# Two graph layers on one core: diagonal blocks joined by a predicated copy, head sums moved to ScalarE and GpSimd, more split buffers, new orders

## The chip, the cores and the metric

The kernel runs on one core of one Trainium2 chip. Its engines are TensorE (PE), VectorE (DVE), ScalarE (ACT), GpSimd (POOL) and SyncE (SP), which here issues all DMAs. The metric is the device time of one execution in microseconds, lower is better. The kernel before took 2216.48 us, the median of 3 runs (2215.21 to 2219.09).

## The reference

16 graphs of 512 nodes with 384 features each pass a tree-shaped graph layer (two sublayers) and then one of masked attention with 12 heads of 32 features. Each is added to its input and normalised over the features. `_layer_norm` is the mean and the deviation over the features with two learned rows; `_split_heads` makes (heads, nodes, 32).

```python
for l in range(2):
    m_left = jnp.einsum('bsh,oh->bso', h, W_left[l])
    m_right = jnp.einsum('bsh,oh->bso', h, W_right[l])
    u_left = jnp.einsum('bih,bjh->bij', h, m_left) / temper
    u_right = jnp.einsum('bih,bjh->bij', h, m_right) / temper
    u = u_left * adj_tri + u_left * diag_mask + u_right * jnp.swapaxes(adj_tri, 1, 2)
    delta_exp_u = jnp.exp(u) * adj
    attention = delta_exp_u / (jnp.sum(delta_exp_u, axis=2, keepdims=True) + 1e-10)
    h_lin = jnp.einsum('bsh,oh->bso', h, W_lin[l]) + b_lin[l]
    ctx = jnp.matmul(attention, h_lin)
    h = jax.nn.relu(_layer_norm(ctx, ln_a[l], ln_b[l]))
...
q, k, v = (_split_heads(x @ W + b) for W, b in ((Wq, bq), (Wk, bk), (Wv, bv)))
scores = jnp.einsum('bhqd,bhkd->bhqk', q, k) / jnp.sqrt(32) + beta * adj[:, None]
scores = jnp.where(adj[:, None] > 0, scores, -9e15)
out = jnp.einsum('bhqk,bhkd->bhqd', jax.nn.softmax(scores, axis=-1), v)
```

Here `adj_tri` is the upper triangle of the adjacency without the diagonal. So the exponents come from the left product above and on the diagonal, and from the right product below it. The kernel holds them transposed, a row j being 128 nodes of the second index: the blocks left of block j come from the left product, those right of it from the right one, and the block on the diagonal from both.

## The kernel before, in words

**Precision.** Most products are made of two halves: a value is split into a float16 high part (ScalarE) and the float16 rest (VectorE), and `split_product` (L643) adds three matmuls for each of the three blocks of features. The context rows do the same with 32-bit parts.

**Steps.** A sublayer of a graph has these steps, each of which fills one PSUM bank of the three `work` banks: `W` (the left or right product with the weights, 6), `lin` (4), `u` (the exponents, 4 rows j; two banks each, the left product in one, the right in the next), `ctx` (4), `T` (transposes, 3), and then `q`, `k`, `v` for three groups of 4 heads. `FILL` numbers the fills in TensorE's order; fill f goes to bank f % 3, and `bank_free` makes TensorE wait until the bank's fill before has been emptied. VectorE's `exponents` (L983) makes a row of exponents in four operations: left blocks (L997, not for j = 0), left half of the diagonal block (L999, into `diag_part`), right blocks with the diagonal one (L1002), and the add of the two halves (L1005). The masks of the halves, `edge_diag` and `edge`, are cut by GpSimd in `select` (L1184). ScalarE then takes the exponential (L840), GpSimd multiplies by the adjacency (L1220), ScalarE makes the high part `e_hi` (L845) and GpSimd or VectorE the low part.

**Attention.** It works in units, one head of 128 queries: 48 a graph, 768 in all. Unit s goes to bank s % 4 of `scores`. TensorE multiplies (`qk`, L765), VectorE masks and takes the maximum (`max`, L1084), ScalarE takes the exponential (`exp`, L899) and the high split (`hi`, L906), VectorE the low split (`lo`, L1090) into one of three buffers `p_split`, SyncE turns it over by a DMA transpose (L610) into one of four `pT`, and TensorE multiplies with the values (`pv`, L779 and L781, eight matmuls) into the bank `heads_out`. So `qk` of unit s waits for `lo` of unit s − 4, `hi` of unit s for the transpose of unit s − 3. After each four units VectorE adds the two halves of the four heads (`reduce`, L1099) and inverts their sums (L1101); the next `pv` waits for that; GpSimd scales (L1248) and adds to the rows (L1254). The operands of `qk` lie in `q_stack` and `k_stack`, which hold all 12 heads; they are loaded from DRAM by group (`get`).

**Order.** The program runs in turns. In turn n, graph n − 1 has its attention, graph n its second sublayer, graph n + 1 its first. Each engine's instructions stand in an order written out by hand in `ORDERS`: a string for each engine and kind of turn, in which "K2 F1" takes two steps from stream K and one from stream F. F is qk, max and exp; K is pv, hi, lo and the transposes; A and B are the two sublayers, G all of them on TensorE; M is the head sums, Q the projections, N the last normalisation. Each engine executes its order without skipping. 'turn' serves turns 1 to 14, 'drain' turn 15, 'last' turn 16.

## Time and profile before

| | us |
|---|---|
| median of 3 runs | 2216.48 |
| the profiled execution | 2214.64 |
| its span | 2212.7 |

| engine | busy us | share | instructions |
|---|---|---|---|
| TensorE, matmuls | 1951.0 | 88% | 16608 |
| VectorE | 1871.9 | 85% | 4590 |
| ScalarE | 1584.3 | 72% | 2842 |
| GpSimd | 1158.3 | 52% | 1433 |
| DMA queue 1 | | 79.3% of 16 engines | 942624 packets |

Busy time is the time in which at least one instruction of the engine runs. TensorE's matmuls overlap: the next starts long before the last one's end, so a busy TensorE need not be at its peak. The clock granted to TensorE was 0.948 of full speed on average. In a group of instructions, the figure after the bar is their summed busy time and the mean of one; the next is the engine's idle time just before them, with what ended it.

### The profile page before, as it was taken

The page shows a single profiled execution, that of the slowest core. Times are in us where ns is not written, and L with a number is a line of the kernel's source. Part 1 is how long each engine was busy: PE and PEld are TensorE (multiplying, and loading weights), DVE is VectorE, ACT ScalarE, POOL GpSimd, SP SyncE. Part 2 cuts the span into 40 slices and gives each one's busy share as a digit, 9 for nine tenths or more (in the row PEclk, how much of TensorE's full clock was granted, in tenths as well). Part 3 has the DMA queues.
Part 4 walks back from the last instruction along what each step waited for, and adds up shares of the span by engine and source line. Part 5 has one row for each costly group of instructions (what it writes and reads, how often), then busy time and mean ns, then how long its engine had stood idle before and what let it go on. Part 6 is the DMA issues. An engine that isn't in the chain of part 4 may idle for free. (4 is left out here: it accounts for less than half of the span.)

```text
span 2212.7 us, 47657 instructions
## 1 busy us (share of the span) xinstructions
PE 1951.0 (88%) x16608; PEld 1247.1 (56%) x16608; DVE 1871.9 (85%) x4590; ACT 1584.3 (72%) x2842; POOL 1158.3 (52%) x1433
## 2 busy tenths in 40 slices
PE   6899899898989989898998989899898999989654
PEld 4566466565656656565665655556565555656332
DVE  4357989889898988989888898888989898988877
ACT  4347777877777787777768777686877777777665
POOL 4463555656455555645556465465646545554421
PEclk9899999999999999999999999999999999999665
DMA  5207898987878888787887888788887987977997
GB/s 192 65 21 167 142 183 170 179 179 153 184 144 190 173 178 182 147 184 148 181 178 160 186 148 192 146 184 173 164 186 154 187 155 173 174 161 156 176 180 146
DMA packets 942863, 361.80 MB, mean 164 GB/s; under 512 B 823968, under 2 KB 917920, under 8 KB 942624
## 3 DMA queue, kind: packets, MB, share of 16 engines
q1 hardware_dynamic: 942624, 358.77, 79.3%
q8 instruction: 131, 2.15, 0.4%
q14 instruction: 108, 0.88, 0.1%
HBM read 119.54 MB, written 37.75 MB: 71 GB/s over the span
## 5 line engine op out<-in xcount | busy, mean ns | idle before, releaser
L899 ACT ACTIVATE scores<-scores,neg_max 128x512 f32<-128x512 f32 x768 | 505.1, 667 | 230.2 <-DVE neg_max L1084 227.6
L1090 DVE SCALAR_TENSOR_TENSOR p_split<-scores,p_split 128x512 f16<-128x512 f32 x768 | 514.1, 680 | 78.5 <-ACT p_split L906 77.5
L1084 DVE CUSTOM_DVE_ANT_0 scores<-scores,bias 128x512 f32<-128x512 f32 x768 | 522.6, 697 | 46.1 <-PE scores L765 42.0
L906 ACT ACTIVATE p_split<-scores 128x512 f16<-128x512 f32 x768 | 452.8, 602 | 71.2 <-DMA pT<-p_split 68.0
L765 PE MATMUL scores<-k_stack,q_stack 96*128 96x512 f16 x768 | 278.0, 401 | 133.6 <-DVE p_split L1090 132.3
L779 PE MATMUL heads_out<-v_sb,pT 128*128 128x66 f16 x3072 | 265.4, 195 | 44.8 <-DMA pT<-p_split 30.1
L779 PEld LDWEIGHTS heads_out<-v_sb,pT 128*128 128x128 f16 x3072 | 222.3, 100 | 107.9 <-DMA pT<-p_split 42.0
L781 PE MATMUL heads_out<-v_sb,pT 128*128 128x34 f16 x3072 | 254.9, 182 | 0.0
L781 PEld LDWEIGHTS heads_out<-v_sb,pT 128*128 128x128 f16 x3072 | 206.1, 98 | 50.5 <-issue 6.0
L1248 POOL TENSOR_TENSOR heads<-heads,inv_sum 128x128 f32<-128x128 f32 x192 | 77.0, 401 | 275.9 <-DVE inv_sum L1101 275.8
L1220 POOL TENSOR_TENSOR erow<-erow,adjT_sb 128x512 f32<-128x512 f32 x128 | 163.7, 1279 | 70.4 <-ACT erow L840 70.4
L713 PE MATMUL work<-hl_hi,e_hi 128*128 128x386 f32 x512 | 186.9, 365 | 11.0 <-POOL e_lo L1210 10.9
L765 PEld LDWEIGHTS scores<-k_stack,q_stack 96*128 96x128 f16 x768 | 69.7, 98 | 210.2 <-DVE p_split L1090 162.2
L1215 POOL TENSOR_TENSOR hl_lo<-lin_rows,hl_hi 128x384 fp32r<-128x384 f32 x128 | 119.4, 933 | 127.0 <-ACT hl_hi L835 125.3
L1210 POOL TENSOR_TENSOR e_lo<-erow,e_hi 128x512 fp32r<-128x512 f32 x96 | 122.8, 1279 | 104.2 <-ACT e_hi L845 103.0
L962 DVE TENSOR_TENSOR hw_lo<-work,hw_hi 128x512 f16<-128x512 f32 x192 | 130.0, 684 | 55.3 <-ACT hw_hi L823 53.3
L714 PE MATMUL work<-hl_lo,e_hi 128*128 128x384 f32 x512 | 174.1, 340 | 0.0
L715 PE MATMUL work<-hl_hi,e_lo 128*128 128x386 f32 x512 | 174.0, 340 | 0.0
L823 ACT CAST hw_hi<-work 128x512 f16<-128x512 f32 x192 | 112.2, 585 | 62.1 <-PE work L650 61.0
L1205 POOL TENSOR_TENSOR bias<-bias,masked 128x512 f32<-128x512 f32 x64 | 81.3, 1271 | 125.0 <-ACT bias L910 125.0
L650 PE MATMUL work<-xb_hi,w_hi 128*128 128x512 f16 x288 | 110.5, 384 | 24.9 <-DVE xb_lo L1067 24.9
L1199 POOL TENSOR_SCALAR masked<-bias 128x512 f32<-128x512 f32 x64 | 123.4, 1929 | 9.6 <-DMA bias<-in_adj 4.3
(126 smaller groups left out, 5606.6 us busy)
## 6 DMA issues: line engine op xcount, KB each, us to landing
qk_dram<-qk_split SPq DMA_DIRECT2D x96, 256.0 KB, 2.8
q_stack<-qk_dram SPq DMA_DIRECT2D x144, 128.0 KB, 2.8
k_stack<-qk_dram SPq DMA_DIRECT2D x144, 128.0 KB, 3.1
adjT_sb<-in_adjT SPq DMA_DIRECT2D x64, 256.0 KB, 3.0
bias<-in_adj SPq DMA_DIRECT2D x64, 256.0 KB, 3.2
xT_stage<-in_xT SPq DMA_DIRECT2D x48, 256.0 KB, 3.6
rows<-in_x SPq DMA_DIRECT2D x16, 768.0 KB, 5.0
pT<-p_split SPq DMA_TRANSPOSE x768, 3.3
```

Of the source, the lines that this page charges most:

```text
L713: nc.tensor.matmul(work[b][:, 0:FEAT + 2], e_hi[:, j, cols], hl_hi[:, j, :], start=(j == 0), stop=False)
L714: nc.tensor.matmul(work[b][:, 0:FEAT], e_hi[:, j, cols], hl_lo[:, j, :], start=False, stop=False)
L715: last = nc.tensor.matmul(work[b][:, 0:FEAT + 2], e_lo[:, j, cols], hl_hi[:, j, :], start=False, stop=(j == NB - 1))
L765: nc.tensor.matmul(scores[s % SCORES][:, :], q_stack[0:3 * HD, h, i * P:(i + 1) * P], k_stack[0:3 * HD, h, :], start=True, stop=True).then ...
L779: nc.tensor.matmul(heads_out[:, cols], pT[:, s % TURNED, j, :], v_sb[:, j, h, :], start=(j == 0), stop=False)
L781: last = nc.tensor.matmul(heads_out[:, high], pT[:, s % TURNED, NB + j, :], v_sb[:, j, h, HD:], start=False, stop=(j == NB - 1))
L899: nc.scalar.activation(scores[s % SCORES][:, :], scores[s % SCORES][:, :], ACT.Exp, bias=neg_max[:, s % UNITS:s % UNITS + 1], scale=-1.0). ...
L906: nc.scalar.mul(p_split[:, s % SPLITS, 0, :], scores[s % SCORES][:, :], P_SCALE).then_inc(p_hi_done, 1)
L962: nc.vector.tensor_sub(hw_lo[:, side, m, :], work[b][:, :], hw_hi[:, side, m, :]).then_inc(emptied[b], 1)
L1084: nc.vector.tensor_tensor_reduce(out=scores[s % SCORES][:, :], in0=scores[s % SCORES][:, :], in1=bias[:, i, :], scale=-1.0 / SCORE_SCALE, ...
L1090: nc.vector.scalar_tensor_tensor(out=p_split[:, s % SPLITS, 1, :], in0=scores[s % SCORES][:, :], scalar=P_SCALE, in1=p_split[:, s % SPLITS ...
L1220: nc.gpsimd.tensor_mul(erow[:, r % E_ROWS, :], erow[:, r % E_ROWS, :], adjT_sb[:, j, :]).then_inc(e_done, 1)
```

## The change

1. The row of exponents gets two fills of another kind. `D` is the left product of the diagonal block alone, 128 columns; `u` is the rest in one bank: left product up to the block, right product from it on. VectorE copies the left half of the diagonal block over the right one inside PSUM, under a triangular mask `below` (`diagonal`), and then makes the whole row in one operation. GpSimd joins the two masks of the block in `edge`.
2. ScalarE copies the four heads and their sums from `heads_out` to `sums`; VectorE keeps the inversion, GpSimd adds the halves.
3. `p_split` has six buffers in place of three and `pT` five in place of four. `q_stack` and `k_stack` hold two groups of heads in place of three. The weights at the start are staged in `p_split` and `pT`, where the stacks served before.
4. All orders are new.

In these rows of VectorE's order a name with a number is a buffer, `scores0` to `scores3` and `work0` to `work2`. Before, around the rows j = 1 and 2 of exponents in graph 8's second sublayer:

```order
L1099 TENSOR_REDUCE heads<-heads_out 128x128
L1101 RECIPROCAL inv_sum<-heads_out 128x4
L1084 ISA scores3,neg_max<-scores3,bias 128x512
L1084 ISA neg_max 128x1
L997 SCALAR_TENSOR_TENSOR erow<-work1,edge 128x128
L999 SCALAR_TENSOR_TENSOR diag_part<-work1,edge_diag 128x128
L1002 SCALAR_TENSOR_TENSOR erow<-work2,edge 128x384
L1005 TENSOR_TENSOR erow<-erow,diag_part 128x128
L1090 SCALAR_TENSOR_TENSOR p_split<-scores2,p_split 128x512
L1090 SCALAR_TENSOR_TENSOR p_split<-scores3,p_split 128x512
```

The same place now:

```order
L1134 RECIPROCAL inv_sum<-sums 128x4
L1020 SCALAR_TENSOR_TENSOR lin_rows<-work0,b_lin_rows 128x384
L1126 SCALAR_TENSOR_TENSOR p_split<-scores3,p_split 128x512
L1029 COPY_PREDICATED work2<-below,work1 128x128
L1120 ISA scores1,neg_max<-scores1,bias 128x512
L1120 ISA neg_max 128x1
L1041 SCALAR_TENSOR_TENSOR erow<-work2,edge 128x512
L1120 ISA scores2,neg_max<-scores2,bias 128x512
L1120 ISA neg_max 128x1
L1126 SCALAR_TENSOR_TENSOR p_split<-scores0,p_split 128x512
```

The reduction is gone, the four operations of a row have become two, and a masking stands between the two. On TensorE, the end of the left product of row j = 2 and the start of the right one, before:

```order
L650 MATMUL work0<-hw_hi,xb_hi 128x384
L650 MATMUL work0<-hw_lo,xb_hi 128x384
L650 MATMUL work0<-hw_hi,xb_lo 128x384
L650 MATMUL work1<-hw_hi,xb_hi 128x256
L650 MATMUL work1<-hw_lo,xb_hi 128x256
```

The same row now, from the last matmuls of the diagonal block to the blocks left of it (the nine matmuls of the right product, also 128x256, follow in the same bank):

```order
L671 MATMUL work0<-hw_hi,xb_hi 128x128
L671 MATMUL work0<-hw_lo,xb_hi 128x128
L671 MATMUL work0<-hw_hi,xb_lo 128x128
L671 MATMUL work1<-hw_hi,xb_hi 128x256
L671 MATMUL work1<-hw_lo,xb_hi 128x256
```

The left product's 384 columns are cut into 128 in one bank and 256 in the next, which the right product now shares. ScalarE's order around one of its new copies of the head sums:

```order
L949 ACTIVATE bias<-bias,beta_col 128x512
L938 ACTIVATE p_split<-scores1 128x512
L944 COPY sums<-heads_out 128x264
L938 ACTIVATE p_split<-scores2 128x512
L929 ACTIVATE scores3<-scores3,neg_max 128x512
```

The copy stands between two high splits, and an exponential is behind it.

```diff
-SPLITS, TURNED = 3, 4
+SPLITS, TURNED = 6, 5
+STACKS = 2
...
         'turn': (
-            "K3 G1 K1 F2 G1 F1 K2 G1 F2 G3 K1 G1 F1 G1 K1 F1 G1 K2 G1 F1 K1 F1 K1 G2 F1 K1 F2 K1 G2 F1 K2 G2 "
...
+            "K2 F1 K1 F1 K1 G2 F2 G1 K1 F1 K1 G1 F1 G1 F1 K1 G1 F2 K1 G2 K1 F2 G1 K2 F1 K1 F1 G2 F1 K1 F1 K2 "
...
         for step in tensor_steps(n):
-            fills[step], f = f, f + (2 if step[0] == "u" else 1)
+            if step[0] == "u":
+                fills[("D",) + step[1:]], f = f, f + 1
+            fills[step], f = f, f + 1
...
             def get(a, m, side):
 
-                if a == 0 and m == 0:
-                    sp.wait_ge(weight_lo, 9)
-                sp.wait_ge(put_done[side], 16 * (KB * a + m + 1))
-                if a:
-                    sp.wait_ge(qk_done, UNITS * (a - 1) + PER_GROUP * (m + 1))
+                t = KB * a + m
+                sp.wait_ge(put_done[side], 16 * (t + 1))
+                need(sp, qk_done, PER_GROUP * (t - STACKS + 1))
...
             def u(g, l, j):
-                f = FILL[("u", g, l, j)]
+                f, b, q = fill(("u", g, l, j))
+                diag, d, q = fill(("D", g, l, j))
...
+                bank_free(diag)
+                product(LEFT, work[d][:, 0:P], nodes).then_inc(work_ready, 1)
+                bank_free(f)
+                if j:
+                    product(LEFT, work[b][:, 0:j * P], slice(0, j * P))
+                product(RIGHT, work[b][:, j * P:], slice(j * P, NODES)).then_inc(work_ready, 1)
...
             def pv(s):
...
                 if c == 0:
-                    need(pe, reduced, s // GROUP)
+                    need(pe, summed, s // GROUP)
...
+            def sums_of_heads(r):
+
+                act.wait_ge(pv_done, GROUP * (r + 1))
+                need(act, merged, r - 1)
+                nc.scalar.copy(sums[:, r % 2, :, :].rearrange("p h c -> p (h c)"),
+                               heads_out[:, 0:GROUP * V_COLS]).then_inc(summed, 1)
...
+            def diagonal(g, l, j):
+
+                b, d = fill(("u", g, l, j))[1], fill(("D", g, l, j))[1]
+                if g == 0 and l == 0 and j == 0:
+                    dve.wait_ge(pool_consts, 2)
+                wait_fill(dve, ("u", g, l, j))
+                nc.vector.copy_predicated(work[b][:, j * P:(j + 1) * P], below[:, :].bitcast(I32),
+                                          work[d][:, 0:P]).then_inc(emptied[d], 1)
+
             def exponents(g, l, j):
...
-                wait_fill(dve, step)
-                if j:
-                    nc.vector.scalar_tensor_tensor(out=erow[:, e, 0:j * P], in0=work[left][:, 0:j * P], scalar=c,
-                                                   in1=edge[:, j, 0:j * P], op0=ALU.mult, op1=ALU.mult)
-                nc.vector.scalar_tensor_tensor(out=diag_part[:, :], in0=work[left][:, j * P:(j + 1) * P], scalar=c,
-                                               in1=edge_diag[:, j, :], op0=ALU.mult, op1=ALU.mult).then_inc(emptied[left], 1)
-                wait_fill(dve, step, 1)
-                nc.vector.scalar_tensor_tensor(out=erow[:, e, j * P:], in0=work[right][:, j * P:], scalar=c,
-                                               in1=edge[:, j, j * P:], op0=ALU.mult, op1=ALU.mult).then_inc(emptied[right], 1)
-                wait_emptied(dve, step, 1)
-                nc.vector.tensor_add(erow[:, e, j * P:(j + 1) * P], erow[:, e, j * P:(j + 1) * P],
-                                     diag_part[:, :]).then_inc(z_done, 1)
+                wait_emptied(dve, ("D", g, l, j))
+                nc.vector.scalar_tensor_tensor(out=erow[:, r % E_ROWS, :], in0=work[b][:, :], scalar=1.0 / (W_SCALE * TEMPER),
+                                               in1=edge[:, j, :], op0=ALU.mult, op1=ALU.mult).then_inc(emptied[b], 1)
...
-            def reduce(r):
-
-                dve.wait_ge(pv_done, GROUP * (r + 1))
+            def invert(r):
+
+                dve.wait_ge(summed, r + 1)
                 need(dve, merged, r - 1)
-                sums = heads_out[:, 0:GROUP * V_COLS].rearrange("p (h c) -> p h c", c=V_COLS)
-                nc.vector.tensor_reduce(heads[:, r % 2, :, :], sums[:, :, 0:2 * HD].rearrange("p h (e d) -> p h d e", e=2),
-                                        axis=AX.X, op=ALU.add)
-                nc.vector.reciprocal(inv_sum[:, r % 2, :], sums[:, :, 2 * HD]).then_inc(reduced, 1)
+                nc.vector.reciprocal(inv_sum[:, r % 2, :], sums[:, r % 2, :, 2 * HD]).then_inc(inverted, 1)
...
-                nc.gpsimd.affine_select(out=edge_diag[:, j, :], in_=adjT_sb[:, j, cols], compare_op=ALU.is_ge,
+                need(pool, selected, g * NB + j)
+                nc.gpsimd.affine_select(out=upper[:, :], in_=adjT_sb[:, j, cols], compare_op=ALU.is_ge,
                                         fill=0.0, base=0, pattern=[[-1, P]], channel_multiplier=1)
                 nc.gpsimd.affine_select(out=edge[:, j, cols], in_=edge[:, j, cols], compare_op=ALU.is_gt,
-                                        fill=0.0, base=0, pattern=[[1, P]], channel_multiplier=-1).then_inc(selected, 1)
+                                        fill=0.0, base=0, pattern=[[1, P]], channel_multiplier=-1).then_inc(diag_cut, 1)
+                pool.wait_ge(diag_cut, g * NB + j + 1)
+                nc.gpsimd.tensor_add(edge[:, j, cols], edge[:, j, cols], upper[:, :]).then_inc(selected, 1)
...
-                pool.wait_ge(reduced, r + 1)
+                pool.wait_ge(summed, r + 1)
+                nc.gpsimd.tensor_add(heads[:, r % 2, :, :], sums[:, r % 2, :, 0:HD], sums[:, r % 2, :, HD:2 * HD]).then_inc(heads_added, 1)
+                pool.wait_ge(heads_added, r + 1)
+                pool.wait_ge(inverted, r + 1)
```

## Rows read from the trace of the kernel before

**Rows 1.** The page, busy us, share of the span and instructions by engine:

```profile
PE 1951.0 (88%) x16608; PEld 1247.1 (56%) x16608; DVE 1871.9 (85%) x4590; ACT 1584.3 (72%) x2842; POOL 1158.3 (52%) x1433
```

**Rows 2.** Stretches: length; busy of PE, PEld, DVE, ACT, POOL; clock; DMA share; GB/s:

```profile
304.00:1993.00 1689.00, 1550.18 (x13482) 999.88 (x13481) 1501.26 (x3719) 1270.32 (x2297) 932.47 (x1154) 0.98 0.84 170
1993.00:2111.00 118.00, 89.79 (x831) 56.49 (x829) 99.49 (x246) 80.65 (x143) 52.52 (x66) 0.83 0.88 169
2111.00:2198.00 87.00, 47.46 (x457) 24.68 (x455) 71.31 (x179) 56.90 (x98) 17.64 (x35) 0.57 0.87 165
```

**Rows 3.** Waits in 304 to 1993 us: us in total, times, longest:

```profile
PE scores L765 <- DVE p_split L1090: 80.1, 79, 2.3
PE work L650 <- DVE xb_lo L1067: 21.0, 24, 1.3
PE heads_out L779 <- DVE inv_sum L1101: 9.8, 13, 0.8
PE heads_out L779 <- DMA pT<-p_split: 6.2, 12, 1.4
PE work L650 <- DVE diag_part L999: 4.5, 14, 0.4
...
ACT p_split L906 <- DMA pT<-p_split: 38.1, 52, 1.9
```

**Rows 4.** Timeline, 1043 to 1050 us: start, us, instruction [idle before, its releaser]:

```profile
1044.48 1.27 POOL L1220 TENSOR_TENSOR erow<-erow,adjT_sb 128x512 f32<-128x512 f32 x1
1044.56 1.34 DVE L1005 TENSOR_TENSOR erow<-erow,diag_part 128x128 f32<-128x128 f32 x1
...
1047.67 0.41 DVE L1099 TENSOR_REDUCE heads<-heads_out 128x128 f32<-128x256 f32 x1
...
1048.01 0.16 DVE L1101 RECIPROCAL inv_sum<-heads_out 128x4 f32<-128x4 f32 x1
...
1048.81 0.39 PE L765 MATMUL scores<-k_stack,q_stack 96*128 96x512 f16 x1 [1.43 <-DVE p_split L1090]
```

**Rows 5.** Groups of VectorE by line; the 128x512 row of L1002 by shape:

```profile
L1099 DVE TENSOR_REDUCE heads<-heads_out 128x128 f32<-128x256 f32 x192 | 79.8, 415 | 5.9 <-PE heads_out L781 5.5
L1101 DVE RECIPROCAL inv_sum<-heads_out 128x4 f32<-128x4 f32 x192 | 32.8, 171 | 0.0
L997 DVE SCALAR_TENSOR_TENSOR erow<-work,edge 128x128 f32<-128x128 f32 (+2 forms) x96 | 39.5, 411 | 5.1 <-PE work L650 5.1
L999 DVE SCALAR_TENSOR_TENSOR diag_part<-work,edge_diag 128x128 f32<-128x128 f32 x128 | 35.6, 278 | 0.0
L1002 DVE SCALAR_TENSOR_TENSOR erow<-work,edge 128x512 f32<-128x512 f32 (+3 forms) x128 | 61.6, 481 | 24.5 <-PE work L650 24.2
L1005 DVE TENSOR_TENSOR erow<-erow,diag_part 128x128 f32<-128x128 f32 x128 | 55.4, 433 | 4.4
...
L1002 DVE SCALAR_TENSOR_TENSOR erow<-work,edge 128x512 f32<-128x512 f32 x32 | 21.9, 686 | 14.5 <-PE work L650 14.5
```

**Rows 6.** Groups of ScalarE and GpSimd by line:

```profile
L853 ACT COPY nat<-work 128x386 f32<-128x386 f32 x128 | 63.3, 494 | 63.9 <-PE work L715 62.7
L1248 POOL TENSOR_TENSOR heads<-heads,inv_sum 128x128 f32<-128x128 f32 x192 | 77.0, 401 | 275.9 <-DVE inv_sum L1101 275.8
```

**Rows 7.** TensorE's timeline, matmuls of 512 columns and of 128:

```profile
1009.24 0.38 PE L650 MATMUL work<-xa_hi,w_hi 128*128 128x512 f16 x1
...
1009.67 0.38 PE L650 MATMUL work<-xa_hi,w_lo 128*128 128x512 f16 x1
...
1071.31 0.22 PE L650 MATMUL work<-w_hi,xc_hi 128*128 128x128 f16 x1
...
1071.42 0.22 PE L650 MATMUL work<-w_hi,xc_lo 128*128 128x128 f16 x1
```

**Rows 8.** Last stage: timeline of ScalarE, and the transposes' issue ns min/median/max in 2111 to 2198:

```profile
2142.20 0.60 ACT L906 ACTIVATE p_split<-scores 128x512 f16<-128x512 f32 x1 [1.61 <-DMA pT<-p_split]
...
L610 SPq DMA_TRANSPOSE pT<-p_split x46: 1231/1242/1905, 2113.0 to 2196.0; - x46
```

More of the change, by code:

```diff
@@ L13 @@
 F16 = mybir.dt.float16
+I32 = mybir.dt.int32
 P = 128
@@ L124, in layer_chain @@
     steps = []
-    for step in layer_fills(g, l):
+    for step in with_diagonals(layer_fills(g, l)) if engine == VECTOR else layer_fills(g, l):
         steps.append(step)
@@ L175, in streams @@
     puts += [("put", one, m, side) for m in (0, 1) for side in (LEFT, RIGHT)] if exists(one) else []
-    gets = [("get",) + put[1:] for put in puts]
+    gets = [("get", late, m, side) for m in (1, 2) for side in (LEFT, RIGHT)] if exists(late) else []
+    gets += [("get", one, 0, side) for side in (LEFT, RIGHT)] if exists(one) else []
     if n < 0:
@@ L391, in graph_layers @@
         edge = sb("edge", [P, NB, NODES], F32)
-        edge_diag = sb("edge_diag", [P, NB, P], F32)
-        diag_part = sb("diag_part", [P, P], F32)
+        upper = sb("upper", [P, P], F32)
+        below = sb("below", [P, P], F32)
         erow = sb("erow", [P, E_ROWS, NODES], F32)
@@ L484, in graph_layers @@
         put_done = [sem("q_put"), sem("k_put")]
-        stacked = [[sem(f"{side}_stacked{m}") for m in range(KB)] for side in "qk"]
+        stacked = [[sem(f"{side}_stacked{i}") for i in range(STACKS)] for side in "qk"]
         qk_done = sem("qk_done")
@@ L953, in _ @@
                         p_high(*at)
+                    elif kind == "sums":
+                        sums_of_heads(*at)
         @block.vector
@@ L1140, in _ @@
                         lin(*at)
+                    elif kind == "D":
+                        diagonal(*at)
                     elif kind == "u":
```

117 lines of the change are left out of this document (66 added, 51 removed), and 70 rows, old and new, of the table ORDERS.

## Prediction

> **What bounds the kernel now.** I read the page's busy line and then the stretches [rows 1, 2]. Their starts and ends are the starts of units 0, 48, ... of the attention, so that 175 to 1993 us holds 14 equal turns of (1993 − 175) / 14 = 129.9 us. In 304 to 1993 us (13 of them) TensorE is busy 1550.18 of 1689 us (92%) and VectorE 1501.26 (89%); ScalarE has 75%, GpSimd 55%, the 16 DMA engines 0.84. So two engines share the bound, and each leaves about a tenth: TensorE idles 138.8 us, 10.7 a turn. Then the waits of the same stretch [rows 3]: 80.1 of these 138.8 us are a `qk` product that waits for the low split of the unit four before it on VectorE, in 79 waits; the same engine is behind 21.0 (the low part of a transposed block), 9.8 (head sums) and 4.5 (a diagonal part). ScalarE waits 38.1 us for a DMA transpose that must have read a split buffer before it is written again, and TensorE 6.2 for a transpose.
>
> Then one such wait in order of time [rows 4]. The add of the diagonal part should take some 0.29 us; it starts at 1044.56 and takes 1.34, until the GpSimd instruction that began at 1044.48 has ended. The low splits behind it come late, and TensorE stands 1.43 us before its `qk` at 1048.81. VectorE has no slack of its own: what is put in front of a low split is handed on to TensorE.
>
> The last stage has attention alone. In 2111 to 2198 us TensorE is busy 47.46 of 87 us and the clock is granted at 0.57, mostly the lower level; VectorE has 71.31. What ends the waits there is the ring of three split buffers: the high split at 2142.20 waits 1.61 us for a transpose [rows 8], whose issue alone takes SyncE 1.24 us.
>
> **The diagonal.** For each of 128 rows of exponents VectorE drops four operations (three for j = 0): 39.5 + 35.6 + 61.6 + 55.4 = 192.1 us [rows 5], 1.50 us each. It adds a predicated copy of 128x128 and one product of 128x512. The product has its own row: 686 ns. The copy has none. The nearest row is the 128x128 operation on PSUM, 278 ns; below it I allow the same width's share of a 512-wide product (0.17 us), above it twice 278 (0.56 us), should it also read what it overwrites. I take 278: 0.96 us each, 123.4 in all, a saving of 68.7 us, 4.3 a turn (8 rows). With the upper price it would be 2.0 a turn, with the lower 5.2.
>
> The add that goes had both inputs in SBUF; its mean of 433 against 278 for the operation of the same width shows that it loses 0.15 us on average to GpSimd. The Trainium skill (SBUF — State Buffer, on engine ports) says that a VectorE operation with two SBUF inputs and a GpSimd operation exclude each other for a whole instruction. The trace agrees in the 1.34 us above. By that rule the predicated copy, with one SBUF input, never waits so, and 278 stands; if it did wait like the add, its price would be the 433 of that row, and the turn would gain 1.2 us less.
>
> A rule speaks against the copy. The same skill (VectorE: DVE Perf Modes, on why PSUM operands drop a tier) gives PSUM a single VectorE read port. If the copy had to read the old block too, by its clock of 0.96 GHz it would take an estimated 0.13 us more, 1.1 us a turn. No row here has such an operation.
>
> TensorE computes the same number of columns; the left product is cut in two for j > 0, which makes 27 more matmuls in each of 32 layers. Matmuls of 128 columns start 55 ns apart and those of 512 columns 215 [rows 7], four times as much for four times the columns, so 864 more cost nothing that I can size; the upper bound, one whole 55 ns each, is 48 us. What does get tighter is the work banks: the left diagonal block now holds its bank until the rest of the row is there. In the row j = 2 the bank must be free by the end of nine matmuls of 128 columns (0.5 us), where nine of 256 and nine of 384 lay between before. The new order puts heads and a score product there, and VectorE's copy stands ahead of a masking; I take no wait for it (below nothing: the 4.5 us of today may go), and keep it as a rival.
>
> **The head sums.** VectorE drops the reduction, 415 ns, and keeps a reciprocal, 171 ns [rows 5]: 12 × 0.415 = 5.0 us a turn. Counted by starts it is less: the reciprocal starts 0.34 us after the reduction [rows 4]. With the 4.3 above VectorE loses 9.3 us of 115.5 a turn by durations, some 7.5 by starts. ScalarE gains a copy of 264 columns; 386 columns took 494 ns [rows 6], which is the upper bound, and in proportion 338 ns the lower; I take 0.40, 4.8 us a turn on 97.7. GpSimd gains one add of 128x128 per group and four per turn for the mask, at the 401 ns of its multiplication of that size [rows 6]: 16 × 0.401 = 6.4 us on 71.7. Both have the room: ScalarE goes to 79%, GpSimd to 60%. The next group's `pv` now waits for the copy, 0.40, where it waited for 0.415 and 0.171, but in ScalarE's queue: for the 9.8 us I take no change (between none of it and twice). Behind the copy in that queue stand a high split and exponentials.
>
> **The buffers.** Six split buffers remove nearly all of ScalarE's 38.1 us, 2.9 a turn; they reach TensorE only through late low splits, and so are in the next term. Two head groups in the stacks make a load wait for the scores two groups back instead of three. A group is 16 units, a third of a turn, 43 us. I cost it at nothing; the cover is that it is issued in the first third of the turn and read in the next.
>
> **The sum.** Of TensorE's 80.1 us I take three quarters as gone, 60.1: VectorE sheds more (7.5 to 9.3 a turn) than is waited for (6.2), but a part of it stands behind the low split that is late. Of the 6.2 us for transposes I take 5. A wait that goes also gives back the tail of the matmul before it, since a 512-column matmul lasts 0.38 us and its successor starts after 0.215 [rows 7]: 70 waits × 0.165 = 11.6 us. (60.1 + 5 + 11.6) / 13 = 5.9 us a turn, 83 us in 14 turns. What is late next are the 21.0 us behind the transposed block, which no part of the change touches. The drain (1993 to 2111) sheds 4 × 0.54 + 12 × 0.415 = 7.1 us on VectorE, which leads there with 99.49 of 118 us: −5. The last stage: VectorE −5.0 and a ring that no longer waits: −8. The start (0 to 175) has no heads, and 0.278 + 0.686 in place of 0.481 + 0.433 behind the last product: 0. Together −96 on the profiled execution of 2214.6 us (span 2212.7), which is 1.9 below the median of 2216.5: 2214.6 − 96 = 2119, and 2120 for the median.
>
> **The rivals.**
> *The DMA engines are next.* 0.84 of 129.9 us is 109 us a turn; at my 124.0 us a turn it would be 0.88, which the drain shows (0.88) but no steady stretch. If queues already cap at 0.86, a turn takes 126.9: −42, with −2 and −4 for the last stages 2167. Against it: deeper buffers need no short latency. 0.13.
> *All of it comes through.* Every wait of TensorE for VectorE or a transpose goes: 121.6 us and 142 tails of 0.165, 11.2 a turn; I give it 10 and −20 for the ends: 2055. Against it: VectorE would be at 89% again. 0.12.
> *The banks.* Eight rows of exponents a turn, each holding TensorE 0.4 us more for the diagonal's bank (or the copy at its upper price): 3.2 a turn, −51 in all: 2164. 0.12.
> *Slower: ScalarE stands before the head sums.* Twelve times a turn it now waits for the last `pv` of a group, with exponentials queued behind. Today VectorE stands 5.5 us in all before that point [rows 5], so the order had placed it late; the new order must do as well. From 0.5 us each (6 a turn) it eats the gain; at 0.7 the turn is 2.5 longer than now, since 8.4 − 5.9: +35 less 13, 2237. For it: ScalarE already waits on VectorE and on DMA. Against: 25% of it is idle. 0.07.
> *The change does not do what it says*: new orders lock the engines no better, and VectorE idles for the 9.3 us, within 10 of 2215. 0.06.
>
> **The numbers.** My forecast of 2120, with 2090 to 2150 around it, has 0.50. The range that leaves 2 in 10 outside takes in the DMA and the bank rival and half of the one below: 2068 to 2185. Less than 0.2% (4.4 us) cannot be told from no change: faster 0.90, same 0.03, slower 0.07.
>
> **What would show it.** VectorE's busy time 1723 us, 149 less than now [rows 1] (68.7 + 79.8); the copy's row near 278 ns and 128 in number; ScalarE near 1661. The wait of `qk` for the low split near 20 us in 13 turns; ScalarE's wait for a transpose gone; a turn of 124. I am wrong if `qk` waits as before, if ScalarE waits for `pv` over 40 us, if work products wait for the predicated copy by over 20 us, or if the DMA share stays at 0.84 in a turn of 127 with `pv` waiting for transposes.

## The result, and the profile after

The changed kernel takes 1992.18 us, the median of 4 runs (1989.66 to 1993.33), against 2215.85 for the kernel before (4 runs): a ratio of 0.8988, 95% interval 0.8973 to 0.9004. The forecast was 2120 with a range of 2068 to 2185. The direction was right, the size was not: 224 us went, where 96 were forecast, and the result lies 76 us below the range.

The page of the profiled execution (busy us, share of the span, instructions; then the chain of work that ended last, 65% of which is TensorE's) answers to [rows 1]:

```profile
span 1989.5 us, 49802 instructions
PE 1875.7 (94%) x17472; PEld 1266.2 (64%) x17472; DVE 1748.0 (88%) x4174; ACT 1619.4 (81%) x3034; POOL 1277.1 (64%) x1691
PE 65%; DVE 14%; ACT 7%; issue 5%; DMA 5%; POOL 2%; SPq 0%; DVEq 0%; ACTq 0%; POOLq 0%
```

The stretches, cut as in [rows 2] at the starts of units 48, 672 and 720 of the attention and at the end of the last stage (length; busy of PE, PEld, DVE, ACT, POOL; clock; DMA share; GB/s). The DMA share adds up the whole time of the packets that start in the stretch, so it can pass 1:

```profile
283.00:1793.00 1510.00, 1487.27 (x14196) 1013.52 (x14195) 1404.03 (x3381) 1299.13 (x2454) 1032.43 (x1364) 1.00 0.97 191
1793.00:1896.00 103.00, 84.94 (x838) 55.95 (x837) 91.36 (x224) 82.33 (x154) 57.22 (x77) 0.87 0.97 184
1896.00:1976.00 80.00, 47.41 (x476) 26.43 (x474) 67.59 (x168) 61.36 (x113) 26.64 (x49) 0.56 1.05 194
```

In the 13 turns of the first row TensorE is busy 98.5% of the time, where it was 92%. It idles 22.7 us there, 1.7 a turn, where it idled 10.7. VectorE is at 93%. The clock is granted in full (1.00), where it was 0.98: in the 13 turns of before it fell to its lower level 19 times, for 71.7 us in all, each time just after TensorE had stood 0.8 to 2.3 us for a low split. In the 13 turns of the changed kernel it never falls.

The waits of the same stretch, against [rows 3] (us in total, times, longest):

```profile
ACT scores L929 <- DVE neg_max L1120: 56.1, 96, 1.2
PE work L757 <- DVE v_sb L1110: 12.8, 13, 1.0
DVE work L1029 <- PE work L671: 9.4, 38, 0.4
PE heads_out L809 <- DMA pT<-p_split: 5.6, 11, 1.0
ACT p_split L938 <- DMA pT<-p_split: 2.6, 5, 1.0
PE work L671 <- DVE xb_lo L1103: 2.4, 12, 0.2
```

The 80.1 us in which TensorE's matmuls stood for the low split have no row here any more. The 21.0 us behind the transposed block are 2.4, and the 38.1 us of ScalarE behind a transpose are 2.6.

The groups of the new and the changed operations, against [rows 5, 6] (busy, mean ns of one | idle before, its releaser):

```profile
L1041 DVE SCALAR_TENSOR_TENSOR erow<-work,edge 128x512 f32<-128x512 f32 x128 | 88.0, 688 | 7.6
L1029 DVE COPY_PREDICATED work<-below,work 128x128 f32<-128x128 int32 x128 | 37.7, 295 | 23.6 <-PE work L671 23.3
L1134 DVE RECIPROCAL inv_sum<-sums 128x4 f32<-128x4 f32 x192 | 32.7, 171 | 14.8 <-ACT sums L944 14.7
L944 ACT COPY sums<-heads_out 128x264 f32<-128x264 f32 x192 | 73.9, 385 | 11.7 <-PE heads_out L811 11.7
L1286 POOL TENSOR_TENSOR heads<-sums 128x128 f32<-128x128 f32 x192 | 94.9, 494 | 136.4 <-ACT sums L944 134.0
```

Two operations a row of exponents, 37.7 + 88.0 = 125.7 us, stand where four took 192.1.

Where the time went, by the starts of the exponentials of units 0, 48, ... (us; "start" is all before unit 0, "end" the 48 units of the last stage and what follows):

| | start | 14 turns, each | drain | end | span |
|---|---|---|---|---|---|
| before | 174.9 | 129.9 | 117.9 | 101.4 | 2212.7 |
| after | 167.4 | 116.1 | 103.1 | 93.1 | 1989.5 |
| forecast of the difference | 0 | −5.9 | −5 | −8 | −96 |
| measured | −7.5 | −13.8 | −14.8 | −8.3 | −223.2 |

So 193 of the 223 us went in the turns. I took them apart by the starts of TensorE's matmuls in the 13 turns: the interval that each matmul needs before the next can start (its duration less the 165 ns by which matmuls in a row overlap, at least 27 ns: an estimate) sums to 1500.1 us before and 1463.6 after, and what the starts lie further apart than that to 202.8 before (177.1 of them in 245 gaps over 0.1 us) and 60.6 after (65 such gaps). A turn lost 10.9 us of gaps, and 2.8 us because the same columns ran at a higher granted clock: 71.7 us at half speed cost 35.9 us in 13 turns, which is 2.8 a turn.

### The profile page after: what moved, and what is told of

Its sections match the earlier page's. It is cut to its first block, busy times and chain, and to the rows that moved or that the text cites. A ratio compares the mean times of both kernels' runs of the same rounds, so it can differ in the third digit from the quotient of the medians.

```text
span 1989.5 us, 49802 instructions
## 1 busy us (share of the span) xinstructions
PE 1875.7 (94%) x17472; PEld 1266.2 (64%) x17472; DVE 1748.0 (88%) x4174; ACT 1619.4 (81%) x3034; POOL 1277.1 (64%) x1691
## 4 chain that ended last, share of the span: by engine, by line
PE 65%; DVE 14%; ACT 7%; issue 5%; DMA 5%; POOL 2%; SPq 0%; DVEq 0%; ACTq 0%; POOLq 0%
PE work L671 43%; PE scores L795 6%; DMA pT<-p_split 5%; PE work L742 4%; PE heads_out L809 4%; PE work L744 3%; PE work L743 3%; DVE scores L1120 3%; DVE p_split L1126 2%; PE heads_out L811 2%; ACT scores L929 1%; DVE xb_lo L1103 1%; ACT p_split L938 1%; DVE qk_split L1009 1%; DVE v_sb L1110 1%
## 5 line engine op out<-in xcount | busy, mean ns | idle before, releaser
L742 PE MATMUL work<-hl_hi,e_hi 128*128 128x386 f32 x512 | 193.6, 378 | 10.9 <-POOL e_lo L1248 10.9
L1286 POOL TENSOR_TENSOR heads<-sums 128x128 f32<-128x128 f32 x192 | 94.9, 494 | 136.4 <-ACT sums L944 134.0
L853 ACT CAST hw_hi<-work 128x512 f16<-128x512 f32 x192 | 112.9, 588 | 39.2 <-PE work L671 37.7
L1253 POOL TENSOR_TENSOR hl_lo<-lin_rows,hl_hi 128x384 fp32r<-128x384 f32 x128 | 119.3, 932 | 35.9 <-ACT hl_hi L865 35.8
L865 ACT CAST hl_hi<-lin_rows 128x384 fp32r<-128x384 f32 x128 | 65.7, 513 | 82.2 <-DVE lin_rows L1020 82.2
L671 PE MATMUL work<-hw_lo,xa_hi 128*128 128x128 f16 (+3 forms) x528 | 128.0, 263 | 0.0
```

The source lines that it names most:

```text
L671: last = nc.tensor.matmul(dst, a(k), b(k), start=(k == 0 and j == 0), stop=(k == KB - 1 and j == 2))
L742: nc.tensor.matmul(work[b][:, 0:FEAT + 2], e_hi[:, j, cols], hl_hi[:, j, :], start=(j == 0), stop=False)
```

## The experiments

The kernels below lie between the two. All ratios are to the kernel before, with a 95% interval.

### The orders and the buffers without the new operations

e1 has the new buffers, stacks and orders, but the four operations of a row and VectorE's reduction, which stands at its earliest place.

```diff
-SPLITS, TURNED = 3, 4
+SPLITS, TURNED = 6, 5
+STACKS = 2
...
         'turn': (
-            "K3 G1 K1 F2 G1 F1 K2 G1 F2 G3 K1 G1 F1 G1 K1 F1 G1 K2 G1 F1 K1 F1 K1 G2 F1 K1 F2 K1 G2 F1 K2 G2 "
+            "K2 F1 K1 F1 K1 G2 F2 G1 K1 F1 K1 G1 F1 G1 F1 K1 G1 F2 K1 G2 K1 F2 G1 K2 F1 K1 F1 G2 F1 K1 F1 K2 "
```

> The operations are those of before (four on VectorE for a row of exponents, the head sums reduced on VectorE), with the changed kernel's orders, six split buffers and stacks for two groups; the reduction stands in VectorE's order where it finds its product ready. Three theories of the 224 us. By VectorE's load (it sheds 9 us a turn, and that is what TensorE was waiting for) this gets little: 2150 to 2200. By the orders (the same work, interleaved so that a low split is never late) it gets most: 2020 to 2070, with VectorE as busy as before, 1870 us, and so over 92% of a turn. By the buffers alone: about what the kernel with the buffers alone gives.

Measured: 2106.23 us, 0.9497 (0.9480 to 0.9514), between the ranges of load and of orders. About half of the gain, 110 us, needs neither the predicated copy nor the moved head sums. The waits of its 13 turns:

```profile
ACT scores L905 <- DVE neg_max L1092: 106.2, 143, 1.5
DVE heads L1107 <- PE heads_out L787: 50.3, 65, 1.3
PE scores L771 <- DVE p_split L1098: 27.4, 78, 0.5
PE work L655 <- DVE diag_part L1007: 10.5, 26, 0.4
PE work L655 <- DVE xb_lo L1075: 4.0, 12, 0.3
```

`qk` waits 27.4 us for the low split where it waited 80.1, and the transposed block costs 4.0 where it cost 21.0, with VectorE's work as heavy as before (1862.0 us busy in the whole run against 1871.9). VectorE's reduction stands 50.3 us for the last `pv` of a group in the same turns, and holds the low splits behind it. So e8 puts each reduction one step of its stream later in VectorE's order:

```diff
-            "M1 F1 K2 F1 K1 F2 B2 K1 F1 K1 F1 B2 K2 B1 F1 M1 N1 F2 K2 B3 F2 K2 M1 N1 B1 F1 K1 F1 K1 B1 K1 F1 "
+            "F1 M1 K2 F1 K1 F2 B2 K1 F1 K1 F1 B2 K2 B1 F1 M1 N1 F2 K2 B3 F2 K2 M1 N1 B1 F1 K1 F1 K1 B1 K1 F1 "
```

> As the kernel with orders and buffers alone (2106), where VectorE stood 64 us ahead of its reductions for TensorE's product; here each reduction stands one step later. If that wait was a price of my placing, 20 to 40 us of it come back: 2070 to 2090. If VectorE at 93% is the bound whatever it waits for: 2100 to 2110. If the next heads then wait for the reduction instead: over 2110.

Measured: 2073.61 us, 0.9354 (0.9338 to 0.9371), as the first theory had it. In its 13 turns:

```profile
DVE heads L1107 <- PE heads_out L787: 19.9, 39, 0.8
PE scores L771 <- DVE p_split L1098: 15.5, 52, 0.5
```

Orders and buffers together are worth 142 of the 224 us, in turns of 121.5 us where e1 has 123.7.

The traces show how. All figures are of 13 turns: the gaps between matmul starts, as above; the time at the lower clock; the waits of `qk` for the low split; and the units whose `qk` started less than 0.15 us after the end of the low split that it needs:

| | turn, us | gaps, us | lower clock, us | waits of `qk`: us, times, longest | under 0.15 us, of 624 |
|---|---|---|---|---|---|
| before | 129.9 | 202.8 | 71.7 | 80.1, 79, 2.3 | 129 |
| buffers alone (e3, below) | 129.4 | 188.0 | 85.3 | 72.2, 67, 2.1 | 107 |
| orders and buffers (e1) | 123.7 | 154.1 | 0 | 27.4, 78, 0.5 | 143 |
| reductions later (e8) | 121.5 | 127.4 | 0 | 15.5, 52, 0.5 | 130 |
| changed | 116.1 | 60.6 | 0 | none | 0 |

The new orders at first leave as many units waiting (78 for 79) and make each wait short. No matmul of e1's turns stands over 1 us, where 61 stood so before, and the clock no longer falls. Of the 5.7 us a turn by which e1 is faster than e3, an estimated 3.3 are the clock (85.3 us at half speed, over 13 turns), and the gaps are 2.6 shorter. The new operations then take out a further 5.1 us of gaps a turn. All five engines' orders were exchanged together; which of them carries the gain no run shows.

### The new operations without the new orders

e2 is the changed kernel with the old strings in `ORDERS`; the copy of the head sums and the reciprocal stand where the old string had the reduction.

> The changed kernel's operations and buffers in the orders of before (the copy of the diagonal stands ahead of its row, ScalarE's copy of the head sums where it finds its product ready, loads of the stacks moved where the smaller stacks allow them). By load: 2010 to 2080, VectorE at 1723 to 1750 us busy, qk's wait for the low split under 20 us. By orders: 2130 to 2200, with qk still waiting 50 us or more. By buffers: as the kernel with buffers alone.

Measured: 2260.97 us, 1.0197 (1.0176 to 1.0219): slower than before, and outside what any of the three theories allowed. Two of its rows, over the whole run:

```profile
ACT sums L944 <- PE heads_out L811: 104.9, 112, 6.2
PE scores L795 <- DVE p_split L1126: 153.4, 167, 4.9
```

ScalarE stands 105 us before its copy, with an exponential and a high split behind it, and `qk` waits 153.4 us for low splits, where it waited 132.3 in the whole run of before. This is the mechanism of the prediction's slower rival.

e7 has the diagonal alone in the old orders, e10 the head sums alone, both with the deeper buffers; e3 has the buffers and the stacks alone, e4 the two-group stacks and the moved loads alone.

```diff
 # e3
-SPLITS, TURNED = 3, 4
+SPLITS, TURNED = 6, 5
+STACKS = 2
 # e7: e3 with
+                bank_free(diag)
+                product(LEFT, work[d][:, 0:P], nodes).then_inc(work_ready, 1)
+                bank_free(f)
 # e10: e3 with
+                act.wait_ge(pv_done, GROUP * (r + 1))
+                nc.scalar.copy(sums[:, r % 2, :, :].rearrange("p h c -> p (h c)"),
+                               heads_out[:, 0:GROUP * V_COLS]).then_inc(summed, 1)
```

> The kernel before with six split buffers, five turned ones and stacks for two groups; operations and orders are those of before but for the loads of the stacks. By the buffers' theory: 2100 to 2150. By load and by orders: 2190 to 2215, ScalarE's wait for transposes (68 us) gone and handed to a wait for VectorE's maximum; the last stage, whose ring of three buffers this opens, gives 5 to 8 us of it.

Measured for e3: 2214.05 us, 0.9985 (0.9975 to 0.9996), against the theory of the buffers. In its 13 turns ScalarE's wait for a transpose is gone, and its wait for VectorE's maximum has gone from 182.9 to 195.0 us:

```profile
ACT scores L907 <- DVE neg_max L1094: 195.0, 171, 2.8
PE scores L773 <- DVE p_split L1100: 72.2, 67, 2.1
```

`qk` still waits 72.2 us of its 80.1. The last stage, which I had put down to the ring of three buffers, takes 89.8 us from its first exponential to its last with six, where it took 86.4 with three.

> The kernel before with the one thing that the others need too, stacks for two groups and their loads moved. All theories: 2216 within 10; the loads are hidden. If it is off by more, the stacks or the loads have a price of their own.

Measured for e4: 2222.49 us, 1.0025 (1.0012 to 1.0037): the smaller stacks and their moved loads cost some 6 us in the old orders. e3 differs from e4 by the rings alone, so the rings are worth 8 us there.

> The diagonal alone in the orders of before, with the buffers: the copy stands right ahead of its row, the reduction where it stood. The kernel with both new parts in the old orders took 2261, with ScalarE standing 105 us before the head sums' product. If that was the loss, this kernel has none of it: VectorE is 4.3 us a turn lighter and the time is 2165 to 2200. If the old orders waste any load that goes (VectorE then waits elsewhere): 2205 to 2220. If the diagonal's banks cost: over 2220, with TensorE waiting for the predicated copy.

Measured for e7: 2196.13 us, 0.9908 (0.9886 to 0.9930), 18 us under e3 and at the slow end of the first theory. What the predicated copy's bank costs TensorE's matmuls in 13 turns is one wait:

```profile
PE work L667 <- DVE work L1016: 1.0, 1, 1.0
```

> The kernel before with the deeper buffers and with the head sums made by ScalarE and GpSimd, in the old orders; the diagonal as before. Theory 'the place in the queue': both new kinds of operation in the old orders took 2261 us, the diagonal alone 2196, so the head sums alone lose: 2214 + (2261 - 2196) = 2279 us, with ScalarE standing 80 to 110 us before its copy for `pv`. Rival 'only both together lose' (VectorE then comes earlier and ScalarE's stand is worth nothing alone): 2200 to 2225 us, with a stand below 50 us.

Measured for e10: 2233.52 us, 1.0071 (1.0052 to 1.0090), 19 us over e3. Neither theory held: the head sums lose alone too, but a third of what the difference of e2 and e7 had asked. ScalarE's stand is in its row, over the whole run:

```profile
ACT sums L926 <- PE heads_out L793: 87.3, 104, 5.9
```

In the old orders the diagonal brings −18 and the head sums +19, and both together +47 (e2 less e3). Why the two lose more together than apart is open: the traces show only that the stand grows from 87.3 to 104.9 us.

### The new orders without one of the new operations

e5 is the changed kernel with the four operations of a row, e6 with VectorE's reduction one step later.

```diff
 # e5: the changed kernel with the rows of before
-                dve.wait_ge(pool_consts, 2)
-                nc.vector.copy_predicated(work[b][:, j * P:(j + 1) * P], below[:, :].bitcast(I32),
-                                          work[d][:, 0:P]).then_inc(emptied[d], 1)
 # e6: the changed kernel without
-                nc.scalar.copy(sums[:, r % 2, :, :].rearrange("p h c -> p (h c)"),
-                               heads_out[:, 0:GROUP * V_COLS]).then_inc(summed, 1)
```

> The changed kernel with the diagonal undone: a row of exponents takes VectorE four operations again and two fills of a bank each; head sums, buffers and orders are the changed ones. Measured so far: turn 129.9 us before, 123.8 with orders and buffers alone (VectorE busy 93% of it), 116.2 with all. Theory of orders and load together: in the new orders VectorE is the bound at about 93%, so its 4.3 us a turn come back as 4.6: a turn of 120 to 121, 2045 to 2065 in all. By the head sums (their move to ScalarE frees TensorE, VectorE's load does not matter): 1995 to 2010. If TensorE alone binds: within 5 of 1992.

Measured for e5: 2019.11 us, 0.9109 (0.9093 to 0.9126), outside all three ranges.

> The changed kernel with the head sums undone: VectorE reduces and inverts from PSUM, one step behind the place where it would find its product ready; diagonal, buffers and orders are the changed ones. Orders and load together: 5.0 us a turn more on VectorE at 93%: a turn of 121 to 122, 2055 to 2075. By the diagonal (the shorter hold of VectorE ahead of the low splits): 1995 to 2020. Together with the kernel with the diagonal undone the two losses should add up to the 114 us between orders alone and all; if they are much less, the parts stand in for each other.

Measured for e6: 2020.52 us, 0.9115 (0.9098 to 0.9133), at the upper end of the diagonal's range and far below that of orders and load.

From e8 (2074) the head sums alone gain 54 us (to e5) and the diagonal alone 53 (to e6); whichever comes second gains only 27 or 28. The two losses add up to 55 us, where the two together gain 81: the parts stand in for each other in part, so something other than VectorE comes up.

### What binds now: work added to one engine

e11 adds 192 matmuls of 512 columns to TensorE, e12 128 copies of 256 columns to VectorE, both to the changed kernel; e16 adds e11's matmuls to the kernel before.

```diff
 # e11; e16 has h in place of slot
+                if h % GROUP == 0:
+                    nc.tensor.matmul(scores[s % SCORES][:, :], q_stack[0:3 * HD, slot, i * P:(i + 1) * P],
+                                     k_stack[0:3 * HD, slot, :], start=True, stop=True)
 # e12
+                nc.vector.tensor_copy(copied[:, r % 2, :], work[b][:, 0:2 * P])
```

> The changed kernel with the score product of every fourth unit issued twice: 192 more matmuls of 512 columns, 215 ns each by their starts, 41 us of TensorE's time and nothing else. Theory 'TensorE is the bound now' (98.5% busy in the steady stretch): all of it comes through: 2025 to 2037 us. Rival 'a chain over several engines is the bound, TensorE only looks busy since its matmuls overlap': less than half of it, below 2012 us.

Measured: 2028.18 us, 0.9148 (0.9131 to 0.9165). 36 of the 41 us come through.

> The changed kernel with one more VectorE operation before each product with `edge`: a copy of 256 columns from PSUM to a buffer that nothing reads, 128 in all, 0.3 to 0.4 us each, 38 to 51 us of VectorE's time. Theory 'TensorE is the bound': the idle tenth of VectorE takes most of it: 1992 to 2010 us. Rival 'VectorE binds as much as TensorE' (93% busy in the steady stretch): 30 us or more come through: 2022 to 2045 us, with `qk` waiting for low splits again.

Measured: 2002.84 us, 0.9032 (0.9015 to 0.9050). The row of the added operation, and the stretch of 13 turns (columns as above):

```profile
L1042 DVE CAST copied<-work 128x256 f16<-128x256 f32 x128 | 53.9, 421 | 8.0 <-DVE work L1030 0.5
```

```profile
285.00:1800.00 1515.00, 1489.42 (x14154) 1010.92 (x14155) 1422.95 (x3479) 1300.28 (x2449) 1032.01 (x1362) 1.00 0.97 190
```

Of 53.9 us added to VectorE 11 come through, a fifth. Counted by starts, as TensorE's are, the copies add 43.3 us (0.34 each), and a quarter comes through, against seven eighths of what TensorE is given. TensorE is the bound of the changed kernel.

> The kernel before with the score product of every fourth unit issued twice, 192 more matmuls of 512 columns, 41 us by their starts, as in the changed kernel, where 36 us came through. Theory 'before, orders and rings bind and TensorE has slack' (10.7 us a turn): half or less comes through: 2217 to 2237 us. Rival 'TensorE was as much the bound before': 2250 us or more.

Measured: 2243.95 us, 1.0119 (1.0104 to 1.0134). 27 of 41 us came through, between the two theories: TensorE set much of the pace before as well, and a third of the added work did not lengthen the run.

### The rings in the new orders

Since the buffers alone gave 2 to 3 us, e9 took them from the changed kernel, and four more kernels followed its result. In e9, e13 and e14 the two tiles keep their size, and only the number of buffers in use is smaller.

```diff
-SPLITS, TURNED = 6, 5
+SPLITS, TURNED = 4, 4
```

> The changed kernel with four split buffers and four turned buffers in place of six and five. Theory 'orders' (the new orders carry the gain, the deeper ring little, as the buffers alone gave 3 us in the old orders): ScalarE waits for a transpose again, 20 to 60 us, but `qk` does not wait for low splits: 1992 to 2010 us. Rival 'the new orders live on the deep ring' (they let the high split run further ahead): ScalarE's wait comes through to `qk` or `pv`, 3 us a turn or more: 2030 to 2060 us.

Measured: 2339.69 us, 1.0583 (1.0517 to 1.0649). The rival's mechanism held, and its range did not: without the deep rings the same program is 348 us slower, and slower than the kernel before. Its waits, over the whole run:

```profile
ACT p_split L938 <- DMA pT<-p_split: 463.6, 266, 6.9
PE scores L795 <- DVE p_split L1126: 161.7, 90, 5.8
```

and those of SyncE's queue:

```profile
SPq L352 <- PE heads_out L811: 517.5, 242, 10.6
```

Beside them the same row of the changed kernel and of the kernel before:

```profile
SPq L352 <- PE heads_out L811: 130.6, 105, 4.8
```

```profile
SPq L338 <- PE heads_out L781: 42.8, 49, 2.1
```

The queue stands until `pv` of four units before has read its turned buffer; the transposes behind it are late, and ScalarE's high split waits for them. Before, three and four buffers cost ScalarE only 38.1 us in 13 turns [rows 3]. The difference is in the orders. When `pv` of a unit starts, the last high split that has started is, in 13 turns, 3.8 units ahead of the last finished `pv` in the kernel before (mean; 2 to 5), and 6.2 in the changed one (3 to 9). A high split may run as far ahead of the last finished `pv` as split and turned buffers together allow: 7 units before, 8 in e9, 11 in the changed kernel. The changed orders ask for up to 9, and in e9 the lead ends at 8.

> The changed kernel with four split buffers and five turned ones. What bound it with four and four (2340 us)? Theory 'total room': in the new orders the high split of a unit runs 6.2 units ahead of its `pv` (mean over the trace), in the old ones 3.8; the room is split plus turned buffers, 11 in the changed kernel, 8 with four and four, here 9: between 2050 and 2250 us, and about the same as six and four would do per buffer. Theory 'the turned ring' (with four and four SyncE's queue stood 518 us for `pv` before a transpose, with six and five 131): one turned buffer more frees most of it: 2000 to 2080 us.

> The changed kernel with six split buffers and four turned ones. Theory 'total room' (10 of 11 units): 2000 to 2080 us, less than with four and five. Theory 'the turned ring': it is as slow as with four and four, 2250 us or more, since a transpose stands in the one queue until `pv` of four units before is done, and every other transfer behind it.

> The changed kernel with five split and five turned buffers. Theory 'total room': ten units as with six and four (2048 us): 2030 to 2070 us. Rival 'each ring has its own threshold' (six and four lost 56 us, four and five 195, so a split buffer is worth more than a turned one): the fifth of six split buffers gone costs about half of 195: 2080 to 2110 us.

> The changed kernel with one buffer more of each kind, seven and six. If TensorE's matmuls are the bound (98.5% busy, and extra matmuls came through by 36 of 41 us): 1985 to 1996 us, no gain. If the rings still bind: SyncE's queue still stands 131 us for `pv` in the changed kernel; with that gone 1965 to 1980 us.

| split, turned buffers | us | ratio | ScalarE waits for transposes, us in 13 turns |
|---|---|---|---|
| 4, 4 (e9) | 2339.69 | 1.0583 (1.0517 to 1.0649) | 382.3 |
| 4, 5 (e13) | 2187.44 | 0.9860 (0.9805 to 0.9915) | 204.4 |
| 6, 4 (e14) | 2048.02 | 0.9229 (0.9205 to 0.9253) | 42.0 |
| 5, 5 (e17) | 2007.92 | 0.9055 (0.9037 to 0.9073) | 37.2 |
| 6, 5 (changed) | 1992.18 | 0.8988 (0.8973 to 0.9004) | 2.6 |
| 7, 6 (e15) | 1985.93 | 0.8958 (0.8944 to 0.8971) | none |

The sum of the two rings orders the kernels but doesn't set the time: five and five is 40 us faster than six and four with the same ten, against the theory of e17 and outside its rival's range too. With four split buffers the fifth turned one is worth 152 us, with six 56; with five turned ones the fifth split buffer is worth 180 us and the sixth 16. With five turned buffers the split ring has its knee at five. Why a split buffer is worth more than a turned one is open. In e13 and e14 the times fall where the theory of total room had put them, and only e17, the second way to have ten, shows that the sum is not the rule. With six and four `pv` pays as well, in 13 turns, against 5.6 us in the changed kernel:

```profile
PE heads_out L809 <- DMA pT<-p_split: 33.5, 31, 2.6
```

e15 asked whether the rings still bind. 6 us less than the changed kernel is within what the theory of TensorE as the bound gave (1985 to 1996). In its turns the high splits are 6.2 units ahead, no more than in the changed kernel: the orders have all the room they use. It is the fastest kernel here by its median. The intervals of the two just part (0.8971 and 0.8973), so the 6 us are barely clear of the noise.

## Why the prediction was wrong, step by step

**The new orders were costed at nothing of their own.** This is the step that failed. The sum took three quarters of `qk`'s 80.1 us as gone because VectorE "sheds more" than is waited for, and so tied the gain to the shed work. e1 and e8 shed none, and gain 110 and 142 us; e2 sheds all, and loses 45. Within the new orders the shed work brings 81 us (from e8 to the changed kernel), near the 96 of the whole sum; in the old orders it brings nothing (+47 us over e3). What the orders did to the wait shows in the distance between the end of the low split of unit s and `qk` of unit s + 4, which needs it, over the 624 units of 13 turns. Its median is 1.0 us before, 1.4 in e1, 1.5 in e8 and 1.8 after. But in e1 and e8 still one unit of five is under 0.15, as before: there `qk` started as soon as it could. Only with the new operations too is none under 0.15, and the least that 95% of the units have is 0.6. In these turns a late VectorE no longer reaches `qk`.

**The clock had no term.** A wait was priced at its length and the tail of the matmul before it. But the long waits also cost the clock: 71.7 us at half speed in 13 turns, 2.8 us a turn, and in e1, where the longest wait for a low split is 0.5 us, all of it has come back.

**"The 21.0 us behind the transposed block, which no part of the change touches"** was wrong in the same way as the first. e1 has the same transposes and splits and waits 4.0 us, where e3, with the buffers but the old orders, still waits 21.0.

**The ceiling was too low.** The rival "all of it comes through" added the named waits (121.6 us) and a tail for each and came to 11.2 us a turn, 2055 us. The starts of the matmuls say what it left out: 202.8 us of gaps in 13 turns, 15.6 a turn, of which 4.7 are left; and the 2.8 us a turn of the clock.

**The buffers** were given 2.9 us a turn of ScalarE's time and no term of their own in TensorE's turns; e3 measured 2 to 3 us for the whole run, and so agrees. The stacks, costed at nothing, took some 6 us in the old orders (e4). What I did not ask is whether the new orders could exist without them. e9 says they could not. A change with two parts that need each other can't be priced part by part.

**The ends.** −5 was forecast for the drain and −14.8 came; −11.0 of it is there with the old operations (e8: 106.9 us). The start was to stay, and e8 has −5.6 of its −7.5. The last stage has −8.3 for −8, but not for the reason given, so this hit is luck: six buffers alone leave it at 89.8 us (e3), new orders with the old operations bring it from 86.4 to 79.7 (e8), and the changed kernel has 79.4.

**The prices held.** The predicated copy takes 295 ns where 278 were taken; 66.4 us are saved on the diagonal where 68.7 were forecast; the product, the reciprocal and ScalarE's copy (385 ns for 400) are as read. The 864 further matmuls, costed at nothing, show no cost: the intervals that matmuls need sum to 1463.6 us in 13 turns with them and to 1465.1 without (e8). GpSimd's add takes 494 ns for 401, and no other engine waits for it. VectorE's busy time is 1748.0 for 1723. ScalarE's is 1619.4 for 1661: its instructions' durations rise by 81.0 us, but the page counts overlapping instructions once, and more of them overlap now (249 us for 203).

**The rule of the engine port** (the Trainium skill, SBUF — State Buffer, on engine ports) was right for the copy as far as the trace shows: all 128 lie between 279 and 332 ns, 76 of them wholly inside a GpSimd instruction, and none is held up as the add of [rows 4] was, 1.34 us. **The rule of the single PSUM read port** (the Trainium skill, VectorE: DVE Perf Modes, on why PSUM operands drop a tier) would have made it an estimated 0.41 us if the old block were read too; no copy took that long. Whether the old block is read, the trace doesn't show.

**The rivals.** *DMA are next*: the engines' share went to 0.97 in the turns and 1.05 in the last stage, and `pv` waits 5.6 us for transposes; there is no cap at 0.86. *The banks*: no matmul of the changed kernel waits for the predicated copy, and VectorE waits 9.4 us in the turns for the product before it; no cost of the copy's bank shows. *ScalarE stands before the head sums*: 11.7 us in the changed kernel, but 87.3 in e10 and 104.9 in e2. The mechanism is there at the price forecast (0.45 us and 0.55 for each of 192 copies, for the 0.5 of the rival), and the new orders keep it away; my reason against it ("the new order must do as well") was no reason from the profile. *The change does not do what it says* fell.

**How the gain adds up.** Buffers −2, orders on top of them −108, each reduction one step later −33, the diagonal −53, the head sums −28: from 2216 over 2214, 2106, 2074 and 2021 to 1992. The last two in the other order are −54 for the head sums and −27 for the diagonal. The second gains less either way; that TensorE is near its bound by then fits e11, but no work was added to e5 or e6 to show it.

## What to carry to other kernels

Where engines run orders written by hand, read for each cross-engine dependency the distance between the producer's end and the consumer's start over all units, not only the waits: 80 us of waits beside a median distance of 1.0 us fell to 15.5 us by order, at no work removed (e8). Price a wait's length and what it does to the clock, which here was 2.8 us a turn on top of the waits. Orders that let one engine run further ahead need rings of that depth, and the ring and the order must be priced together: deeper rings were worth 8 us in the old orders (three and four to six and five, e4 to e3) and 348 in the new ones (four and four to six and five). The ceiling of what a tighter schedule gives is the sum of the gaps between starts, plus what the clock gives back; adding a known amount of work to one engine at a time shows which engine is the bound.

## What the runs showed of the hardware

- A predicated copy of 128x128 f32 inside PSUM, with an int32 mask in SBUF, takes 295 ns (279 to 332), 17 ns more than an operation of the same width with one PSUM input [rows 5].
- The 16 DMA engines stood at a share of 0.97 for 1510 us, with the transposes' median time from issue to landing at 3.6 us in the whole run against 3.3 before; in that stretch TensorE's matmuls waited 5.6 us for transposes.
- TensorE's granted clock, in 13 turns: 0.98 before, where 61 matmuls stood over 1 us, and it fell to the lower level (half) 19 times, just after stands of 0.8 to 2.3 us; 1.00 in e1, where none stood over 1 us, and in e8, where 13 did and the longest stood 1.16 us; 1.00 after; 0.94 in e9. Over whole runs it was 0.948 before, 0.968 in e1, 0.966 after and 0.919 in e9.
- GpSimd's add of two 128x128 blocks took 455 to 916 ns (median 462). The 14 over 500 ns of the 192 all overlap a VectorE instruction that also has two SBUF inputs (`e_lo`, L1048). The multiplication of the same size kept its mean (399 for 401).
